# Writing out the four attention batches of a one-core transformer block, in place of a loop on the engines

## The chip, the core and the metric

The kernel runs on one core of a Trainium2 chip. The metric is the device time of one launch in microseconds (us). The core's engines run side by side and meet at semaphores: TensorE (PE in the profile, its weight loads PEld), VectorE (DVE), ScalarE (ACT), GpSimd (POOL) and SyncE (SP, which issues the DMAs).

## The reference

One transformer block in float32 on an input of 4 batches of 1024 tokens by 256 channels: layer norm, causal attention with 16 heads of 16 channels, residual, layer norm, and a feed-forward network (FFN) with low-rank experts, residual.

```python
q = _layernorm((x @ Wq.T).reshape(N, L, H, D).transpose(0, 2, 1, 3), gq, bq)
k = _layernorm((x @ Wk.T).reshape(N, L, H, D).transpose(0, 2, 1, 3), gk, bk)
v = (x @ Wv.T).reshape(N, L, H, D).transpose(0, 2, 1, 3)
scores = jnp.where(causal, jnp.einsum('nhld,nhmd->nhlm', q, k), NEG)
attn = jax.nn.softmax(scores, axis=-1)
out = jnp.einsum('nhlm,nhmd->nhld', attn, v).transpose(0, 2, 1, 3).reshape(N, L, EMB)
x = x + out @ Wo.T + bo
x = x + ffn(_layernorm(x))
```

## The kernel before, in words

The attention is cut into 16 *units*: unit n = 4b + g is batch b (0 to 3) and head group g (0 to 3, four heads each). A unit is 12 *steps*, e = 0 to 11. A step is one pair of a block of 512 queries and a block of 128 keys.

Work of several units is interleaved. In a step of unit n, PE does these things in a written order (`slots`, L524):

- the scores of unit n (`score_pair`, matmuls at L471), which ACT turns into exponentials (L662);
- the scores of unit n+1 for the row maxima (`max_pair`, L431, and the causal mask, L441), which DVE reduces (L915);
- the products of unit n's probabilities with v (`pv_step`, L489), the transposes back (`u_round`, L383), which DVE normalises (`normalise`, L929 and L932);
- the transposes of q and k of unit n+2 (`qk_turn`), and the q, k, v products of units n+2 and n+3 (`qkv_round`, L402);
- in units with g = 1, the transposes of the next batch's normalised x (`x_round`, L383).

All these results go into seven PSUM banks (`ring`). A planner that runs while the program is built hands them out: `take` (L365) gives the bank that its model of PE, ACT and DVE frees first, and has PE wait (`free`, L361) until the last reader of that bank is done. Scores and maxima come in pairs of two banks, so a pair has two such waits ahead of its first matmul. A unit has 20 pairs of scores and 20 pairs of maxima. Every bank is noted under the section it was planned for (`section`, `bank`), so that the readers on ACT and DVE find it.

The batches are run by `batches` (L206), on each of the five engines for itself:

- steps 0 to 3 of unit 0 are written out ahead of the loop (`ROT = 4`);
- a loop on the engine (`Fori`, L209) runs three times. Its body is unit 4b from step 4 on, units 4b+1 to 4b+3, and steps 0 to 3 of unit 4b+4. So the loop's back edge lies between steps 3 and 4 of units 4 and 8, and its exit between steps 3 and 4 of unit 12;
- the rest of unit 12 and units 13 to 15 are written out behind the loop.

In the loop the batch number sits in a register. The semaphore counts that an engine waits for are worked out from it by register instructions; where one instruction needs two waits, one sits on such a register instruction. In the parts that are written out the counts are constants; there one of the two waits sits on an instruction that only waits.

One body serves three batches, so the banks must stand the same at its start and at its end. PE sees to that at the end of every stretch that ends at step 3: it waits for the readers of all seven banks.

```python
                if hi == ROT:
                    for i in range(BANKS):
                        free(i)
```

Behind the attention stands the FFN (`mixture`), with a loop of its own (L1121).

Of the kernel before, what the change touches and what calls it, by code (L numbers as in the profile page):

```python
# [98 lines left out]
X_ROUNDS = EC * QB  # L99
ROT = 4  # L100
P_RING = 4
# [12 lines left out]
def attention(nc, sems, spill, x, w_qkv, affine_in, w_attn, b_attn, w_xa, attn, ident, x_in, w_out_hi, w_out_lo, w_xa_hi, w_xa_lo, bias_out):  # L114
# [5 lines left out]
    with ctx:  # L120
# [84 lines left out]

        def batches(eng, slots):  # L206

            slots(0, 0, 0, ROT, first=True)
            with eng.Fori(0, B - 1) as b:  # L209
                for g in range(GROUPS):  # L210
                    slots(b, g, ROT if g == 0 else 0, NSTEP)
                slots(b + 1, 0, 0, ROT)
            for g in range(GROUPS):
                slots(B - 1, g, ROT if g == 0 else 0, NSTEP)

        def next_units(b, g):

            last = isinstance(b, int) and b == B - 1
            return [not last or g + i < GROUPS for i in (1, 2, 3)]

        def ends(b, g, back=0):

            return isinstance(b, int) and b * GROUPS + g == UNITS - 1 - back

        def section(b, g):

            return (b if isinstance(b, int) else "loop", g)

# [29 lines left out]
        def split_turned(eng, n, half):  # L258
            cols = slice(half * BANK, (half + 1) * BANK)
            eng.wait_ge(affine, QB * n + half + 1)  # L260
            if not (isinstance(n, int) and n == 0):
                eng.wait_ge(spilled[half], SPILL_INC * n)
            eng.sem_inc(exp_seen, 1)
            eng.tensor_copy(turned_hi[:, cols], turned[:, cols]).then_inc(hi_done, 1)
            eng.wait_ge(hi_done, QB * n + half + 1)
            eng.tensor_tensor(turned_lo[:, cols], turned[:, cols], turned_hi[:, cols].bitcast(F32),
                                    ALU.subtract).then_inc(split_done, 1)

        @block.sync
        def _(sp):  # L270
# [6 lines left out]
            def spill_rows(n, half):  # L277

                sp.wait_ge(split_done, QB * n + half + 1)
                if not (isinstance(n, int) and n == 0):  # L280
# [30 lines left out]

            def slots(b, g, lo, hi, first=False):
                n = b * GROUPS + g
                n1, n2, _ = next_units(b, g)
                for e in range(lo, hi):
# [5 lines left out]
                    if e == ROT and g == 0 and isinstance(b, int) and b == B - 1:  # L321
                        sp.wait_ge(x_turned, X_ROUNDS * B)
                        sp.dma_start(x_in[:, BT:2 * BT, :], x[0]).then_inc(block_loaded, 16)
# [31 lines left out]
            store_maxima(0, 0, 0)  # L355
            batches(sp, slots)

        @block.tensor
        def _(pe):
# [163 lines left out]

            def slots(b, g, lo, hi, first=False):  # L524
# [3 lines left out]
                turns_x = g == 1 and not (isinstance(b, int) and b == B - 1)  # L528
                where = section(b, g)
                for e in range(lo, hi):  # L530
                    maxes = list(max_pairs_of_step(e)) if n1 else []
# [68 lines left out]
        def _(act):  # L600
# [19 lines left out]
            def store_qkv(n, g, r, where):  # L620
                act.wait_ge(qkv_ready, QKV_ROUNDS * n + r + 1)
                if r == 0 and not (isinstance(n, int) and n == 0):
                    act.wait_ge(scaled, n)
# [12 lines left out]
            def store_turned(n, half, where):  # L636

                act.wait_ge(qk_turned, QB * n + half + 1)
                if not (isinstance(n, int) and n == 0):
                    act.wait_ge(split_done, QB * n + half - 1)  # L640
# [25 lines left out]

            def slots(b, g, lo, hi, first=False):
# [3 lines left out]
                more = not (isinstance(b, int) and b == B - 1)  # L671
                turns_x = g == 1 and more
                where = section(b, g)
                for e in range(lo, hi):
                    for i in range(len(step_pairs(e))):
# [52 lines left out]
            store_max(0, 0, ("prologue", 0))  # L728
            batches(act, slots)
            store_u(UNITS - 1, 1)  # L730

        @block.gpsimd
        def _(pool):
# [39 lines left out]
            def split_max(n, qb):  # L773
# [7 lines left out]
                src = src[:].rearrange("p t h -> p h t")  # L781
                if not (isinstance(n, int) and n == 0):
                    pool.wait_ge(max_turned, QB * (n - 1) + qb + 1)
# [14 lines left out]

            def slots(b, g, lo, hi, first=False):
                n = b * GROUPS + g  # L800
                n1, n2, n3 = next_units(b, g)
                for e in range(lo, hi):
                    if e == 0:
# [22 lines left out]
            split_max(0, 0)  # L826
            batches(pool, slots)

        @block.vector
        def _(dve):  # L830
# [9 lines left out]
            def tiles_of(b):  # L840

                return BT if isinstance(b, int) and b == B else TT

            def x_stats(b, tiles):
                if tiles_of(b) == BT:
                    dve.wait_ge(block_x1_done, 2)
                elif tiles[0] == 0 and not (isinstance(b, int) and b == 0):
                    dve.wait_ge(x_loaded, 16 * (b + 1))
# [57 lines left out]
            def reduce_pair(n, m, where):  # L906
# [3 lines left out]
                for parity in range(2):  # L910
                    dve.wait_ge(max_scores[parity], NMAX * n + m + 1)
                    if parity == 0 and m in (0, NMAX0) and not (isinstance(n, int) and n == 0):
                        dve.wait_ge(max_lo, QB * (n - 1) + qb + 1)
# [20 lines left out]

            def slots(b, g, lo, hi, first=False):
                n = b * GROUPS + g
                n1, n2, n3 = next_units(b, g)
                more = not (isinstance(b, int) and b == B - 1)
                turns_x = g == 1 and more
                where = section(b, g)  # L940
                for e in range(lo, hi):
                    maxes = list(max_pairs_of_step(e)) if n1 else []
# [73 lines left out]
            merge_max(0)  # L1016
            batches(dve, slots)
            normalise(UNITS - 1, B - 1, GROUPS - 1, 1, "end")
# [645 lines left out]
```

## Time and profile before

| | |
|---|---|
| Time of the kernel before, median of 3 runs | 1024.6 us (1023.56 to 1032.15) |
| Time of the profiled execution | 1034.77 us |
| Span of its records, first to last instruction | 1033.0 us |
| TensorE clock granted over the span | 0.941 of full speed |
| Attention / FFN in the span | to about 668 us / from there on |

In the profile a line such as "242.52 0.80 PE L471 MATMUL ring<-q_t,k_t ... x2 [5.30 <-issue]" is: start in us, time in us, engine, line of the code, operation, what it writes and reads, how many in a row, and in brackets how long the engine was idle before it and what ended that. "issue" means that nothing that the profile shows held it. PEclk is the granted TensorE clock as a share of 2.4 GHz; the two levels are 1.0 (2.4 GHz) and 0.5 (1.2 GHz).

### The profile page before, as it was taken

To read this page: it belongs to the slowest core of one execution; us is meant where nothing else is said; L and a number is where in the kernel's file an instruction comes from. 1 tells how busy PE (TensorE), PEld (TensorE's weight loads), DVE (VectorE), ACT (ScalarE), POOL (GpSimd) and SP (SyncE) were. 2 spreads that over 40 slices of the span, in tenths; PEclk is the share of its full clock that TensorE was granted. 3 is DMA by queue.
4 is the path that set the end of the run, shared out by engine and by line. 5 is a ranking of instruction groups with operands and counts; after the bars stand their busy time and mean duration, and the time that the engine had idled before them with its cause. 6 is when DMAs were issued, how large, how long until landed. Compare 5 with 4: busy or idle time off the path is not lost. (4 is left out here: it accounts for less than half of the span.)

```text
span 1033.0 us, 21589 instructions
## 1 busy us (share of the span) xinstructions
PE 923.3 (89%) x7072; PEld 640.1 (62%) x7072; DVE 682.8 (66%) x1412; ACT 564.4 (55%) x1208; POOL 353.6 (34%) x413
## 2 busy tenths in 40 slices
PE   1679899997899997899989998879999999999996
PEld 1645555554555554555555543468888988889885
DVE  7487977766978776968775866364656466565542
ACT  2316567665567665666755756734444444444453
POOL 5204324333334522333431431222433424334232
PEclk9867999998999998999996989969999999999999
DMA  1371432452443353253254250040011010110000
GB/s 71 83 163 56 112 92 49 110 125 62 106 99 73 80 133 96 65 124 90 45 137 93 62 116 2 20 151 21 1 62 62 0 61 0 61 61 0 22 21 22
DMA packets 37203, 72.48 MB, mean 70 GB/s; under 512 B 5488, under 2 KB 6896, under 8 KB 36848
## 3 DMA queue, kind: packets, MB, share of 16 engines
q1 hardware_dynamic: 37104, 71.21, 27.0%
q8 instruction: 56, 0.92, 0.4%
q14 instruction: 43, 0.35, 0.1%
HBM read 37.64 MB, written 29.36 MB: 65 GB/s over the span
## 5 line engine op out<-in xcount | busy, mean ns | idle before, releaser
L915 DVE TENSOR_REDUCE maxima<-ring 128x1 f32<-128x512 f32 (+3 forms) x640 | 368.3, 629 | 121.9 <-PE ring L441 69.5
L662 ACT ACTIVATE prob<-ring 128x512 f32<-128x512 f32 (+2 forms) x640 | 306.6, 565 | 141.3 <-PE ring L471 140.6
L796 POOL TENSOR_SCALAR_AFFINE_SELECT prob<-prob 128x512 f32<-128x512 f32 x128 | 81.7, 639 | 312.2 <-ACT prob L662 312.1
L431 PE MATMUL ring<-k_t,q_t 48*128 48x512 f32 (+3 forms) x768 | 149.8, 414 | 33.9 <-ACT prob L662 19.9
L471 PE MATMUL ring<-q_t,k_t 64*128 64x512 f32 (+3 forms) x768 | 154.0, 427 | 18.2 <-issue 10.9
L1433 POOL TENSOR_TENSOR h<-h 128x512 f32<-128x512 f32 x64 | 83.0, 1297 | 215.0 <-ACT h L1355 215.0
L489 PE MATMUL u_ps<-prob,v_one 128*32 128x512 f32 (+3 forms) x1536 | 153.3, 518 | 1.0 <-ACT u_sb L647 0.5
L1559 DVE TENSOR_TENSOR h_lo<-h,h_hi 128x512 fp32r<-128x512 f32 x64 | 54.5, 851 | 125.2 <-ACT h_hi L1362 125.2
L431 PEld LDWEIGHTS ring<-k_t,q_t 48*128 48x128 f32 x768 | 75.4, 200 | 85.5 <-ACT prob L662 54.5
L471 PEld LDWEIGHTS ring<-q_t,k_t 64*128 64x128 f32 x768 | 70.9, 194 | 77.4 <-issue 40.1
L1351 ACT ACTIVATE h<-h_ps,bias_in 128x512 f32<-128x512 f32 x64 | 44.0, 688 | 107.4 <-PE h_ps L1249 107.4
L489 PEld LDWEIGHTS u_ps<-prob,v_one 128*32 128x32 f32 x1536 | 41.4, 113 | 66.8 <-issue 41.2
L402 PE MATMUL ring<-w_hi,xt_hi 128*128 128x192 f32 x256 | 76.8, 300 | 0.0
L1273 PE MATMUL y_ps<-w_out_hi,h_hi 128*128 128x256 f32 x256 | 74.3, 290 | 2.3 <-DVE h_lo L1559 2.3
L402 PE MATMUL ring<-w_lo,xt_hi 128*128 128x192 f32 x256 | 72.4, 283 | 0.0
L1273 PE MATMUL y_ps<-w_out_lo,h_hi 128*128 128x256 f32 x256 | 72.2, 282 | 0.0
L1362 ACT ACTIVATE h_hi<-h 128x512 fp32r<-128x512 f32 x64 | 40.5, 632 | 58.0 <-POOL h L1433 58.0
L1273 PE MATMUL y_ps<-w_out_hi,h_lo 128*128 128x256 f32 x256 | 72.0, 281 | 0.0
L402 PE MATMUL ring<-w_hi,xt_lo 128*128 128x192 f32 x256 | 72.0, 281 | 0.0
L441 PE MATMUL ring<-causal,select 64*128 64x128 bf16 (+2 forms) x768 | 59.1, 233 | 0.0
L625 ACT ACTIVATE raw<-ring 128x256 f32<-128x256 f32 x64 | 24.7, 385 | 54.0 <-PE ring L402 51.0
L402 PEld LDWEIGHTS ring<-w_hi,xt_hi 128*128 128x128 f32 x256 | 51.2, 200 | 4.5 <-issue 1.9
(178 smaller groups left out, 1727.7 us busy)
## 6 DMA issues: line engine op xcount, KB each, us to landing
spill_dram<-turned_hi SPq DMA_DIRECT2D x64, 256.0 KB, 3.5
q_t<-spill_dram SPq DMA_DIRECT2D x64, 192.0 KB, 3.8
k_t<-spill_dram SPq DMA_DIRECT2D x64, 192.0 KB, 4.4
spill_dram<-turned_lo SPq DMA_DIRECT2D x64, 128.0 KB, 3.3
y_dram<-y_sb SPq DMA_DIRECT2D x16, 256.0 KB, 2.0
a_in<-attn SPq DMA_DIRECT2D x7, 512.0 KB, 3.2
f_x_in<-x_dram SPq DMA_DIRECT2D x7, 512.0 KB, 3.9
x_work<-x_dram SPq DMA_DIRECT2D x3, 1024.0 KB, 5.0
```

What stands on the lines that cost most here:

```text
L402: last = nc.tensor.matmul(to[:, i * 3 * HW:(i + 1) * 3 * HW], a[:, c, tok], w[:, c, g, :], start=t == 0, stop=t == len(terms) - 1)
L431: last = nc.tensor.matmul(to[parity][:, i * w:(i + 1) * w], q_t[rows, g % 2, slab, qt * P:(qt + 1) * P], k_t[rows, g % 2, slab, k0:k0 + w] ...
L441: last = nc.tensor.matmul(ends, select[rows, half, :], causal[rows, 0:wide].unsqueeze(1).broadcast_to([ROWS, many, wide]), start=False, st ...
L471: last = nc.tensor.matmul(to[parity][:, c * w:(c + 1) * w], k_t[rows, g % 2, slab, kt * P:(kt + 1) * P], q_t[rows, g % 2, slab, q0:q0 + w] ...
L489: last = nc.tensor.matmul(u_ps[2 * D * h:2 * D * (h + 1), BANK - w:BANK], v_one[:, g, kt, h, :], prob[:, e % P_RING, h % 2, h // 2, 0:w], ...
L662: nc.scalar.activation(prob[:, e % P_RING, parity, s0:s1, 0:w], bank(where, "scores", 2 * pair + parity)[:, 0:(s1 - s0) * w].rearrange("p ...
L796: nc.gpsimd.affine_select(out=tile, in_=tile, compare_op=ALU.is_ge, fill=0.0, base=0, pattern=[[0, HG], [1, P]], channel_multiplier=-1).th ...
L915: nc.vector.tensor_reduce(maxima[qb][:, slot - KPB * qb, h0:h0 + 2 * many - 1:2], bank(where, "max", 2 * m + parity)[:, 0:many * w].rearra ...
L1273: last = nc.tensor.matmul(y_ps[j][:, t, :], a[:, i % 2, tok], w[:, i, :], start=i == t == m == 0, stop=i == FC - 1 and t == 1 and m == 2, ...
L1351: nc.scalar.activation(h1[:, i % 2, :], h_ps[i % 2][:], ACT.Relu, bias=bias_in[:, i:i + 1]).then_inc(h1_done, 1)
L1433: nc.gpsimd.tensor_tensor(h[:, i % 2, :], h1[:, i % 2, :], h2[:, i % 2, :], ALU.add).then_inc(h_added, 1)
L1559: nc.vector.tensor_tensor(h_lo[:, i % 2, :], h[:, i % 2, :], h_hi[:, i % 2, :].bitcast(F32), ALU.subtract).then_inc(h_lo_done, 1)
```

## The change

`batches` becomes an ordinary loop of the program that builds the kernel. All 16 units are written out one after the other, each with steps 0 to 11, under section names of their own. There is no `Fori` in the attention, no register for the batch, and no wait for all seven banks behind step 3; the planner runs on through all units. The work of every unit stays the same, and so does its order within a step. The FFN keeps its loop. Lines of the changed kernel are 5 lower on PE (L471 is L466 there).

```diff
-ROT = 4
...
-        def batches(eng, slots):
-
-            slots(0, 0, 0, ROT, first=True)
-            with eng.Fori(0, B - 1) as b:
+        def batches(slots):
+
+            for b in range(B):
                 for g in range(GROUPS):
-                    slots(b, g, ROT if g == 0 else 0, NSTEP)
-                slots(b + 1, 0, 0, ROT)
-            for g in range(GROUPS):
-                slots(B - 1, g, ROT if g == 0 else 0, NSTEP)
+                    slots(b, g)
...
         def section(b, g):
 
-            return (b if isinstance(b, int) else "loop", g)
+            return b, g
...
-            def slots(b, g, lo, hi, first=False):
+            def slots(b, g):
+                first = b == g == 0
                 n = b * GROUPS + g
...
-                    if e == ROT and g == 0 and not isinstance(b, int):
+                    if e == 4 and g == 0 and b < B - 1:
                         sp.wait_ge(x_turned, X_ROUNDS * (b + 1))
                         sp.dma_start(x_in[:].rearrange("p (h t) e -> p h t e", h=QB),
-                                     x[bass.ds(QB * b + QB, QB)].rearrange("h p t e -> p h t e")
+                                     x[QB * b + QB:QB * b + 2 * QB].rearrange("h p t e -> p h t e")
                                      ).then_inc(x_loaded, 16)
...
-                if hi == ROT:
-                    for i in range(BANKS):
-                        free(i)
...
-            batches(pe, slots)
+            batches(slots)
```

The first place is PE between steps 3 and 4 of unit 4. Before, this is the loop's back edge; L383 is `u_round`, L367 the waits for banks, L471 step 4's first scores.

```order
L383 MATMUL ring<-ident,u_sb 128x128 [waits exp_done]
L383 MATMUL ring<-ident,u_sb 128x128 x3
L367 REGISTER_ALU
L367 REGISTER_ALU [waits exp_done]
L367 ISA [waits exp_done]
L367 REGISTER_ALU [waits max_reduced]
L367 ISA [waits max_reduced]
L367 REGISTER_ALU [waits max_reduced] x2
L209 REGISTER_ALU [waits attn_done]
L209 COMPARE_AND_BRANCH
```

After, at the same place (L378 is `u_round`, L466 the scores, L426 the maxima):

```order
L378 MATMUL ring<-ident,u_sb 128x128 [waits exp_done,u_stored]
L378 MATMUL ring<-ident,u_sb 128x128 x3
L466 MATMUL ring<-q_t,k_t 128x512 [waits exp_done,max_reduced,max_rows1]
L466 MATMUL ring<-q_t,k_t 128x512
L426 MATMUL ring<-k_t,q_t 128x512 [waits exp_done,max_reduced,qk_rows1]
L426 MATMUL ring<-k_t,q_t 128x512
```

The seven waits for every bank's last reader and the branch are gone; step 4's first pair waits for its own two banks.

The second place is PE in step 8 of unit 2, inside the loop before. Each first matmul of a pair needs two waits (`exp_done` counts ACT's exponentials, `max_reduced` DVE's maxima).

```order
L383 MATMUL ring<-ident,u_sb 128x128 x3
L367 REGISTER_ALU
L367 REGISTER_ALU [waits exp_done]
L471 MATMUL ring<-q_t,k_t 128x512 [waits max_reduced]
L471 MATMUL ring<-q_t,k_t 128x512
L367 REGISTER_ALU
L367 ISA [waits exp_done]
L431 MATMUL ring<-k_t,q_t 128x384 [waits max_reduced]
L431 MATMUL ring<-k_t,q_t 128x384
```

After:

```order
L378 MATMUL ring<-ident,u_sb 128x128 x3
L466 MATMUL ring<-q_t,k_t 128x512 [waits max_reduced,exp_done]
L466 MATMUL ring<-q_t,k_t 128x512
L426 MATMUL ring<-k_t,q_t 128x384 [waits max_reduced,exp_done]
L426 MATMUL ring<-k_t,q_t 128x384
```

The register instructions between the matmuls are gone. Both waits now stand ahead of the matmul; the one named first stands on an instruction that only waits and that this list doesn't show by itself.

## Rows read from the trace of the kernel before

**Rows 1.** The page's head and its first part: busy time, share, instructions.

```profile
span 1033.0 us, 21589 instructions
PE 923.3 (89%) x7072; PEld 640.1 (62%) x7072; DVE 682.8 (66%) x1412; ACT 564.4 (55%) x1208; POOL 353.6 (34%) x413
```

**Rows 2.** Busy time by stretch: units 4, 6, 8 and 12, with the columns' names.

```profile
core 0: us, PE busy (x) PEld busy (x) DVE busy (x) ACT busy (x) POOL busy (x), PEclk, DMA share, GB/s
227.33:270.01 42.68, 36.41 (x310) 21.27 (x307) 29.07 (x63) 24.29 (x56) 13.35 (x18) 0.88 0.41 102
309.75:344.40 34.65, 32.72 (x310) 18.90 (x306) 26.36 (x50) 23.70 (x56) 13.45 (x18) 1.00 0.41 94
...
379.05:420.33 41.28, 34.35 (x310) 20.27 (x307) 29.10 (x63) 23.98 (x56) 13.38 (x18) 0.92 0.41 105
529.41:572.25 42.84, 39.74 (x310) 23.20 (x306) 26.71 (x50) 24.45 (x56) 13.36 (x18) 0.80 0.37 89
```

**Rows 3.** Timeline around step 4 of unit 4; PE's first scores there in units 8, 12.

```profile
236.56 0.66 PE L383 MATMUL ring<-ident,u_sb 128*128 128x128 f32 x4
...
238.28 0.42 DVE L932 TENSOR_TENSOR attn<-ring,rden 128x256 f32 x1
...
242.52 0.80 PE L471 MATMUL ring<-q_t,k_t 64*128 64x512 f32 x2 [5.30 <-issue]
...
243.87 0.69 DVE L915 TENSOR_REDUCE maxima<-ring 128x1 f32<-128x512 f32 x1 [5.16 <-PE ring L431]
...
394.52 0.80 PE L471 MATMUL ring<-q_t,k_t 64*128 64x512 f32 x2 [5.59 <-issue]
...
541.06 0.49 PE L471 MATMUL ring<-q_t,k_t 64*128 64x512 f32 x2 [1.76 <-DVE attn L932]
```

**Rows 4.** Instructions of line L209: PE's branch; ns least, median, most; first, last start.

```profile
L209 PEldq COMPARE_BRANCH  x3: 83/3499/3791, 238.8 to 540.9; - x3
```

**Rows 5.** Timeline of PE, steps 8 to 10: unit 6 in the loop, then unit 12.

```profile
333.16 0.50 PE L471 MATMUL ring<-q_t,k_t 64*128 64x512 f32 x2
...
336.35 0.45 PE L471 MATMUL ring<-q_t,k_t 64*128 64x384 f32 x2
...
337.44 0.50 PE L431 MATMUL ring<-k_t,q_t 48*128 48x512 f32 x2 [0.24 <-ACT prob L662]
...
339.73 0.39 PE L471 MATMUL ring<-q_t,k_t 64*128 64x256 f32 x2
...
560.78 0.50 PE L471 MATMUL ring<-q_t,k_t 64*128 64x512 f32 x2
...
564.11 0.45 PE L471 MATMUL ring<-q_t,k_t 64*128 64x384 f32 x2
...
565.29 0.50 PE L431 MATMUL ring<-k_t,q_t 48*128 48x512 f32 x2 [0.34 <-ACT prob L662]
...
567.58 0.39 PE L471 MATMUL ring<-q_t,k_t 64*128 64x256 f32 x2
```

**Rows 6.** Timeline of PE, start of steps 0 and 4: unit 7 in the loop, unit 13.

```profile
344.40 0.50 PE L471 MATMUL ring<-q_t,k_t 64*128 64x512 f32 x2
...
354.13 0.50 PE L471 MATMUL ring<-q_t,k_t 64*128 64x512 f32 x2
...
572.25 0.50 PE L471 MATMUL ring<-q_t,k_t 64*128 64x512 f32 x2
...
582.32 0.50 PE L471 MATMUL ring<-q_t,k_t 64*128 64x512 f32 x2
```

**Rows 7.** Busy time by stretch: unit 6, steps 4 to 7.

```profile
319.49:333.16 13.67, 12.42 (x102) 6.82 (x102) 10.98 (x20) 10.46 (x22) 5.82 (x7) 1.00 0.19 40
```

**Rows 8.** Busy time by stretch: units 1 and 5, which transpose x; unit 1's idle PE.

```profile
115.29:158.00 42.71, 37.84 (x327) 22.21 (x324) 33.48 (x70) 26.57 (x62) 13.40 (x18) 0.92 0.33 76
270.01:309.75 39.74, 35.28 (x326) 20.72 (x322) 33.20 (x70) 26.46 (x62) 13.45 (x18) 1.00 0.34 81
...
124.16 1.09 PE L383 MATMUL ring<-ident,x_work 128*128 128x128 f32 x8 [1.32 <-DVE maxima L915]
```

More of the change, by code:

```diff
@@ L204, in attention @@
         block = ctx.enter_context(nc.Block())
[L206 to L209 removed]
+        def batches(slots):
+            for b in range(B):
                 for g in range(GROUPS):
[L211 to L214 removed]
+                    slots(b, g)
         def next_units(b, g):
[L218 to L219 removed]
+            return [b * GROUPS + g + i < UNITS for i in (1, 2, 3)]
         def ends(b, g, back=0):
[L223 removed]
+            return b * GROUPS + g == UNITS - 1 - back
         def section(b, g):
[L227 removed]
+            return b, g
         def bank(where, use, i):
@@ L260, in split_turned @@
             eng.wait_ge(affine, QB * n + half + 1)
-            if not (isinstance(n, int) and n == 0):
+            if n:
                 eng.wait_ge(spilled[half], SPILL_INC * n)
@@ L279, in spill_rows @@
                 sp.wait_ge(split_done, QB * n + half + 1)
-                if not (isinstance(n, int) and n == 0):
+                if n:
                     sp.sem_inc(rows_seen, 1)
@@ L522, in out_project, with slots @@
                 last.then_inc(out_ready, 1)
-            def slots(b, g, lo, hi, first=False):
+            def slots(b, g):
+                first = b == g == 0
                 n = b * GROUPS + g
@@ L527, in slots @@
                 g1, g2, g3 = (g + 1) % GROUPS, (g + 2) % GROUPS, (g + 3) % GROUPS
-                turns_x = g == 1 and not (isinstance(b, int) and b == B - 1)
+                turns_x = g == 1 and b < B - 1
                 where = section(b, g)
-                for e in range(lo, hi):
+                for e in range(NSTEP):
                     maxes = list(max_pairs_of_step(e)) if n1 else []
@@ L621, in store_qkv @@
                 act.wait_ge(qkv_ready, QKV_ROUNDS * n + r + 1)
-                if r == 0 and not (isinstance(n, int) and n == 0):
+                if r == 0 and n:
                     act.wait_ge(scaled, n)
@@ L638, in store_turned @@
                 act.wait_ge(qk_turned, QB * n + half + 1)
-                if not (isinstance(n, int) and n == 0):
+                if n:
                     act.wait_ge(split_done, QB * n + half - 1)
@@ L670, in slots @@
                 g1, g2, g3 = (g + 1) % GROUPS, (g + 2) % GROUPS, (g + 3) % GROUPS
-                more = not (isinstance(b, int) and b == B - 1)
+                more = b < B - 1
                 turns_x = g == 1 and more
                 where = section(b, g)
-                for e in range(lo, hi):
+                for e in range(NSTEP):
                     for i in range(len(step_pairs(e))):
@@ L781, in split_max @@
                 src = src[:].rearrange("p t h -> p h t")
-                if not (isinstance(n, int) and n == 0):
+                if n:
                     pool.wait_ge(max_turned, QB * (n - 1) + qb + 1)
@@ L797, in mask_step, with slots @@
                                         pattern=[[0, HG], [1, P]], channel_multiplier=-1).then_inc(masked, 1)
-            def slots(b, g, lo, hi, first=False):
+            def slots(b, g):
+                first = b == g == 0
                 n = b * GROUPS + g
                 n1, n2, n3 = next_units(b, g)
-                for e in range(lo, hi):
+                for e in range(NSTEP):
                     if e == 0:
@@ L846, in x_stats @@
                     dve.wait_ge(block_x1_done, 2)
-                elif tiles[0] == 0 and not (isinstance(b, int) and b == 0):
+                elif tiles[0] == 0 and b:
                     dve.wait_ge(x_loaded, 16 * (b + 1))
@@ L911, in reduce_pair @@
                     dve.wait_ge(max_scores[parity], NMAX * n + m + 1)
-                    if parity == 0 and m in (0, NMAX0) and not (isinstance(n, int) and n == 0):
+                    if parity == 0 and m in (0, NMAX0) and n:
                         dve.wait_ge(max_lo, QB * (n - 1) + qb + 1)
@@ L933, in normalise, with slots @@
                                         rden[:].unsqueeze(3).broadcast_to([P, KPB, HG, D]), ALU.mult).then_inc(attn_done, 1)
-            def slots(b, g, lo, hi, first=False):
+            def slots(b, g):
+                first = b == g == 0
                 n = b * GROUPS + g
                 n1, n2, n3 = next_units(b, g)
-                more = not (isinstance(b, int) and b == B - 1)
+                more = b < B - 1
                 turns_x = g == 1 and more
                 where = section(b, g)
-                for e in range(lo, hi):
+                for e in range(NSTEP):
                     maxes = list(max_pairs_of_step(e)) if n1 else []
```

17 lines of the change are left out of this document (9 added, 8 removed).

## The prediction, made before the changed kernel was run

> **What bounds the kernel now.** I read the page first, then the busy time cut unit by unit, then the timeline at the places where a unit was longer than its neighbours. PE is busy for 89% of the span [rows 1]. In a unit inside the loop's body, PE is busy for 32.72 of 34.65 us at full clock, while DVE has 26.36 and ACT 23.70 (the stretch from 309.75 in [rows 2]). So PE sets the pace, and its waits are the only slack: 1.93 us in such a unit.
>
> The units that hold a seam of the loop stick out. Units 4 and 8 hold the back edge and unit 12 the exit, and they take 42.68, 41.28 and 42.84 us for the same PE work (310 matmul records in each) [rows 2]. The timeline says where the time goes. In unit 4 PE ends its transposes at 237.22 and does its next matmul at 242.52, idle for 5.30 us. DVE finishes the last read that PE waits for at 238.70. From there on PE is in its branch, whose two taken cases took 3.50 and 3.79 us; the case that was not taken, at the exit, took 0.083 us [rows 3, 4]. In unit 8 the hole is 5.59 us, in unit 12, with only the drain in it, 1.76 us [rows 3]. DVE sits idle with PE (5.16 us), so nothing is done in the meantime [rows 3]. Behind each hole PE also runs at the lower of its two clock levels for a while: the mean granted clock is 0.88, 0.92 and 0.80 in these units and 1.00 in unit 6 [rows 2].
>
> **What the change takes away.** Without a loop there is no drain of all banks, no branch, and the first pair of step 4 waits for its own banks as it does in units 5 to 7. The planner's choice matters only there: I compared which bank each take follows, and of the 90 takes of a unit it differs in 13 in units 4 and 8 alone, where it becomes that of unit 6. So I price these three units at unit 6's length [rows 2]: 42.68 - 34.65 = 8.03 for unit 4, 41.28 - 34.65 = 6.63 for unit 8, 42.84 - 34.65 = 8.19 for unit 12. Together that is 22.85 us. Of that 5.30 + 5.59 + 1.76 = 12.65 is the holes themselves. The other 10.20 is what follows them, mostly the low clock: 2.73, 1.04 and 6.43.
>
> The other four engines lose their branches and register instructions too. They stand idle at the seam anyway, so I price that at nothing. The work that would cover it is PE's: wherever PE is behind, theirs is hidden. The DMA of the next x keeps its place in step 4 and its wait; SP issues the same list.
>
> **What the change adds.** The same code, written out, is not quite as fast. The trace shows it, since units 12 and 13 are written out already. Steps 8 and 9 take 336.35 - 333.16 = 3.19 and 339.73 - 336.35 = 3.38 us in the loop (unit 6), and 564.11 - 560.78 = 3.33 and 567.58 - 564.11 = 3.47 us written out (unit 12, by then at full clock) [rows 5]. That is 0.14 + 0.09. In step 9 one wait shows it by itself: the pair of maxima that waits for ACT is held for 0.24 us in the loop and 0.34 written out [rows 5]. Steps 0 to 3 take 354.13 - 344.40 = 9.73 us in the loop (unit 7) and 582.32 - 572.25 = 10.07 written out (unit 13, the same PE work up to there): 0.34 more [rows 6]. Steps 10 and 11 cost nothing: 344.40 - 339.73 = 4.67 us, and 572.25 - 567.58 = 4.67 [rows 5, 6].
>
> My reading: in the loop, the wait that comes last tends to sit on the matmul itself, and the earlier one on a register instruction that is needed anyway. Written out, the late one sits on an instruction of its own, and the matmul starts some 0.09 us later behind it. Queued behind the waiting pair is the rest of PE's list, and behind PE both ACT and DVE, so a held pair delays everything unless another engine is late anyway.
>
> For steps 4 to 7 there is no clean row: unit 12 runs them at the low clock, unit 13 lacks a round of products. From below I take 0, since DVE carries its largest share here (10.98 of 13.67 us [rows 7]) and a stretch that DVE sets isn't made longer by a later PE. From above I take the rate of the measured steps: 0.57 us for the 24 pairs of steps 0 to 3 and 8 to 11, less the four of steps 10 and 11, is 0.0285 a pair; steps 4 to 7 have 16 pairs, 0.46 us. I take 0.15, nearer to the lower end, since PE has 12.42 of 13.67 busy and DVE is the engine it waits for at such places. A unit then costs 0.14 + 0.09 + 0.34 + 0.15 = 0.72 us more, between 0.57 and 1.03. From step 4 of unit 0 to step 3 of unit 12 these are 12 units: 8.6 us, between 6.8 and 12.4.
>
> **The sum.** Against the profiled execution's own time: 1034.77 - 22.85 + 8.6 = 1020.5. That execution is 10.2 us above the median of the timed runs, and 2.6 above the slowest of them. I can't see their clock. A hole above 5 us is followed by the low clock both times it occurs, so I keep these two terms. The exit's hole is small, and the same kind of hole elsewhere is followed by the low clock only sometimes: PE is idle for 1.32 us in unit 1 and the unit runs at 0.92 of the clock, 42.71 us; unit 5 has the same work and stays at 1.00, 39.74 us [rows 8]. So for the timed runs I take half of the exit's 6.43 us, 3.2. That gives 12.65 + 2.73 + 1.04 + 3.2 = 19.6 us gained, 8.6 lost, 11.0 in all: 1024.6 - 11.0 = 1013.6 us.
>
> **A rule weighed against the trace.** The term of 22.85 us holds two taken branches on PE of 3.50 and 3.79 us [rows 4]. The Trainium skill (Advanced Engine Details and Errata, Control Flow Timing) gives a compare-and-branch as about 108 ns. By that figure the loop would cost almost nothing here, the gain would be 7.1 us smaller, and the time 1020.7. The trace agrees for the branch that isn't taken and disagrees for PE's two taken ones by a factor of over 30; the measurement decides, and I leave this no chance of its own.
>
> **The rivals.**
>
> Rival 1 is that the longer waits are hidden. With the seams gone, ACT and DVE may have the bank free sooner, so that a late start of PE costs little. For it: steps 10 and 11 show no cost. Against it: the steps of units 12 and 13 were measured at full clock and do show one. Then the gain is 19.6 us: 1005.0.
>
> Rival 2 is that the clock gives less. Either the timed runs lose little clock at the exit (3.2 us less gained), or units 5 and 9 now fall to the low clock at their 1.32 us hole as unit 1 did (42.71 - 39.74 = 2.97 us each, 5.9 us in all). For it: PE's waits there get a little longer. Against it: unit 5 kept the clock with the same work. With 5.9 us more the time is 1019.5; with both, 1022.7.
>
> Rival 3 is that the waits outweigh the loop, and the kernel gets slower. Place: every pair of PE in the 12 units that leave the loop. Price: 0.09 us each, as the wait of step 9 shows. If each of the 40 pairs of a unit were held, that is 3.6 us a unit, 43 us in 12 units, and 1048. It turns to slower from 19.6 / 12 / 0.09 = 18 held pairs a unit. For it: all pairs get the new wait. Against it: the measured cost of steps 0 to 3 and 8 to 11 is that of about 6 held pairs out of 24.
>
> For a change that doesn't do what it says I see no room: in the order of the changed kernel the branch and the drain are gone from PE.
>
> **How the numbers follow.** My forecast, 1013.6, has 0.64, with its own range of 1009 to 1018: the waits at one of their ends (1.8 us less or 3.8 more) or the exit's clock at one of its own (3.2 either way), and part of the other. Rival 1 has 0.16, rival 2 0.16, rival 3 0.04. A measurement of this kernel can tell about 1% from no change, that is 10.2 us, or a time of 1014.4. My forecast lies just beyond that; of its 0.64 I give 0.40 to faster and 0.24 to within 1%. Faster: 0.40 + 0.16 = 0.56. Within 1%: 0.24 + 0.16 = 0.40. Slower: 0.04. The range is 1004 to 1021: it takes in rival 1 and most of rival 2 and leaves out the slower end.
>
> **What would show it.** In the profile of the changed kernel, units 4, 8 and 12 at full clock should take about 35.4 us, with no idle PE above 0.5 us between steps 3 and 4. Units 2, 3, 6, 7, 10 and 11 should grow from 34.65 to about 35.4, between 35.2 and 35.7; steps 8 and 9 should read 3.33 and 3.47. If they stay at 34.65, rival 1 is right; if they go to 36.5 and above, rival 3's mechanism is at work. I would be wrong outright if a new hole stood between steps, if a unit without a seam ran at the low clock in every execution, or if the FFN, which isn't touched, moved by more than its clock does.

## The result, and the profile after

The changed kernel takes 1015.93 us (median of 12 runs, 1013.36 to 1018.57), the kernel before 1023.76 us in the same comparison (12 runs, 1019.16 to 1032.42). The ratio is 0.9909, with a 95% interval of 0.9883 to 0.9935: 9.3 us less, between 6.7 and 12.0. The two medians themselves lie 7.8 us apart, inside this interval. The forecast was 1013.6, with a range of 1004 to 1021. The profiled execution took 1015.82 us.

The head of the page of the changed kernel, which answers to [rows 1]:

```profile
span 1014.1 us, 19908 instructions
...
PE 908.1 (90%) x7072; PEld 635.9 (63%) x7072; DVE 684.4 (67%) x1412; ACT 564.1 (56%) x1208; POOL 353.5 (35%) x413
```

PE is busy for 15 us less with the same 7072 matmuls, and the granted clock over the span is 0.960 where it was 0.941: the same pair of scores took 0.80 us behind the jump back of unit 4, at the low clock, and 0.49 at the exit, at the high one [rows 3]. 1681 instructions are gone. That is the difference of 2412 register instructions fewer and 754 more that only wait, 559 of these on PE (the small rest are moves and branches). None of them counts as busy time.

Busy time by stretch, for units 4, 5, 6, 8, 12 and 14 of the changed kernel, as in [rows 2, 8]:

```profile
core 0: us, PE busy (x) PEld busy (x) DVE busy (x) ACT busy (x) POOL busy (x), PEclk, DMA share, GB/s
225.71:260.88 35.17, 32.91 (x311) 19.39 (x307) 29.26 (x63) 23.82 (x56) 13.43 (x18) 1.00 0.49 122
260.88:304.23 43.35, 37.99 (x327) 22.71 (x324) 33.59 (x70) 26.66 (x62) 13.40 (x18) 0.92 0.33 74
304.23:339.40 35.17, 32.94 (x311) 19.39 (x307) 26.58 (x50) 23.82 (x56) 13.45 (x18) 1.00 0.38 91
374.57:409.77 35.20, 32.93 (x311) 19.41 (x308) 29.27 (x63) 23.81 (x56) 13.44 (x18) 1.00 0.46 122
520.48:555.67 35.19, 32.94 (x311) 19.41 (x308) 26.57 (x50) 23.81 (x56) 13.44 (x18) 1.00 0.44 108
586.82:622.83 36.01, 30.05 (x254) 14.25 (x250) 25.29 (x48) 21.23 (x46) 8.16 (x13) 0.91 0.14 25
```

Units 4, 8 and 12 went from 42.68, 41.28 and 42.84 us [rows 2] to 35.17, 35.20 and 35.19, at full clock. They now read like unit 6, and unit 6 itself went from 34.65 to 35.17: the written-out waits cost 0.52 us here. Unit 5 is new: it kept the clock before (39.74 us at 1.00 [rows 8]) and loses it now (43.35 us at 0.92). Unit 1 is the other way round: 42.71 us at 0.92 before [rows 8], 40.36 at 1.00 now.

The timeline at the three old seams, step 4 of units 4, 8 and 12, with the transposes ahead of the first:

```profile
235.18 0.66 PE L378 MATMUL ring<-ident,u_sb 128*128 128x128 f32 x4
235.76 0.50 PE L466 MATMUL ring<-q_t,k_t 64*128 64x512 f32 x2
...
236.69 0.49 PE L466 MATMUL ring<-q_t,k_t 64*128 64x512 f32 x2 [0.18 <-DVE maxima L910]
...
384.63 0.50 PE L466 MATMUL ring<-q_t,k_t 64*128 64x512 f32 x2
...
530.53 0.50 PE L466 MATMUL ring<-q_t,k_t 64*128 64x512 f32 x2
```

Where 5.30, 5.59 and 1.76 us of idle PE stood [rows 3], the first scores follow the transposes without a gap, and the second pair waits 0.18 us for DVE, as it does in unit 6.

PE in unit 6, first the starts of steps 0 and 4, then steps 8 to 10; these answer to [rows 5, 6]:

```profile
304.23 0.50 PE L466 MATMUL ring<-q_t,k_t 64*128 64x512 f32 x2
...
314.28 0.50 PE L466 MATMUL ring<-q_t,k_t 64*128 64x512 f32 x2
...
327.93 0.50 PE L466 MATMUL ring<-q_t,k_t 64*128 64x512 f32 x2
...
331.25 0.44 PE L466 MATMUL ring<-q_t,k_t 64*128 64x384 f32 x2
...
332.44 0.49 PE L426 MATMUL ring<-k_t,q_t 48*128 48x512 f32 x2 [0.33 <-ACT prob L655]
...
334.72 0.51 PE L466 MATMUL ring<-q_t,k_t 64*128 64x256 f32 x4
```

Steps 8 and 9 take 331.25 - 327.93 = 3.32 and 334.72 - 331.25 = 3.47 us (3.19 and 3.38 before). Steps 0 to 3 take 10.05 us (9.73 before). Steps 4 to 7 take 327.93 - 314.28 = 13.65 us, and 13.67 before [rows 7]: nothing. The maxima of step 9 are held 0.33 us, where the loop held them 0.24 [rows 5].

Holes are left in the attention that have nothing to do with the loop's seams. Two of them matter here. The first row is in unit 5, the second at the start of unit 14:

```profile
269.76 1.06 PE L378 MATMUL ring<-ident,x_work 128*128 128x128 f32 x8 [1.23 <-DVE maxima L910]
...
589.89 0.44 PE L426 MATMUL ring<-k_t,q_t 48*128 48x128 f32 x4 [2.56 <-DMA k_t<-spill_dram]
```

After the first one unit 5 falls to the low clock. In the second one PE waits for the rows of unit 15; in the profile of before the same wait was 1.16 us:

```profile
605.08 0.44 PE L431 MATMUL ring<-k_t,q_t 48*128 48x128 f32 x4 [1.16 <-DMA k_t<-spill_dram]
```

### The profile page after: what moved, and what is told of

Its sections match the earlier page's. It is cut to its first block and busy times, and to the rows that moved or that the text cites. A ratio compares the mean times of both kernels' runs of the same rounds, so it can differ in the third digit from the quotient of the medians.

```text
span 1014.1 us, 19908 instructions
## 1 busy us (share of the span) xinstructions
PE 908.1 (90%) x7072; PEld 635.9 (63%) x7072; DVE 684.4 (67%) x1412; ACT 564.1 (56%) x1208; POOL 353.5 (35%) x413
## 5 line engine op out<-in xcount | busy, mean ns | idle before, releaser
L426 PE MATMUL ring<-k_t,q_t 48*128 48x512 f32 (+3 forms) x768 | 146.6, 400 | 43.2 <-ACT prob L655 29.6
L466 PE MATMUL ring<-q_t,k_t 64*128 64x512 f32 (+3 forms) x768 | 150.6, 417 | 6.0 <-ACT prob L655 3.2
L484 PE MATMUL u_ps<-prob,v_one 128*32 128x512 f32 (+3 forms) x1536 | 149.1, 506 | 1.0 <-ACT u_sb L640 0.4
L426 PEld LDWEIGHTS ring<-k_t,q_t 48*128 48x128 f32 x768 | 76.1, 194 | 91.3 <-ACT v_one L619 23.5
L466 PEld LDWEIGHTS ring<-q_t,k_t 64*128 64x128 f32 x768 | 69.8, 189 | 64.9 <-issue 29.3
```

The source lines that it names most:

```text
L426: last = nc.tensor.matmul(to[parity][:, i * w:(i + 1) * w], q_t[rows, g % 2, slab, qt * P:(qt + 1) * P], k_t[rows, g % 2, slab, k0:k0 + w] ...
L466: last = nc.tensor.matmul(to[parity][:, c * w:(c + 1) * w], k_t[rows, g % 2, slab, kt * P:(kt + 1) * P], q_t[rows, g % 2, slab, q0:q0 + w] ...
L484: last = nc.tensor.matmul(u_ps[2 * D * h:2 * D * (h + 1), BANK - w:BANK], v_one[:, g, kt, h, :], prob[:, e % P_RING, h % 2, h // 2, 0:w], ...
```

## The experiments

The ratios are to the kernel before, run beside each group on the same chip; its medians there were 1026.11 (e1 to e4), 1024.22 (e5 to e8) and 1028.69 us (e9, e10).

### e1: the late wait on the matmul

The changed kernel, with the two waits of a pair written in the other order, so that the wait for the second bank, which comes last, is on the matmul itself and the earlier one on the instruction that only waits. `pair=True` is given by the scores and the maxima.

```diff
-            def free(i):
-
-                for done, count in readers[i]:
+            def free(i, pair=False):
+
+                held.extend(readers[i])
+                readers[i] = ()
+                if not pair:
+                    release()
+
+            held = []
+
+            def release():
+
+                for done, count in reversed(held):
                     pe.wait_ge(done, count)
-                readers[i] = ()
...
+                held.clear()
...
```

> The changed kernel with one thing moved: where a pair of PE has two banks to wait for, the wait for the second bank is written first, so that it sits on the matmul itself and the other one on the instruction that only waits. Theory (the price of writing out is the late wait on an instruction of its own): units 2, 3, 6, 7, 10 and 11 fall from 35.17 us to about 34.65 (34.5 to 34.8), steps 8 and 9 read 3.19 and 3.38 again, and the kernel is 6 to 8 us faster than the changed kernel, ratio to the kernel before 0.984 (0.981 to 0.988). Rival (the price is the longer code itself, for example fetching it): the units stay at 35.17 and the ratio at 0.991.

Measured: 1004.84 us, ratio 0.9794 (0.9767 to 0.9821). The windows of units 6 and 14 (columns as above):

```profile
297.25:331.88 34.63, 32.71 (x310) 18.92 (x306) 26.54 (x50) 23.72 (x56) 13.48 (x18) 1.00 0.42 94
...
575.69:607.14 31.45, 27.25 (x254) 13.05 (x250) 25.27 (x48) 21.04 (x46) 8.16 (x13) 1.00 0.14 28
```

PE at the starts of steps 8 and 9 of unit 6, and step 9's held maxima:

```profile
320.58 0.50 PE L477 MATMUL ring<-q_t,k_t 64*128 64x512 f32 x2
...
323.83 0.45 PE L477 MATMUL ring<-q_t,k_t 64*128 64x384 f32 x2
...
324.92 0.50 PE L436 MATMUL ring<-k_t,q_t 48*128 48x512 f32 x2 [0.24 <-ACT prob L666]
```

No wait, bank or matmul was added or taken away, and the unit is back at 34.63 us, the maxima of step 9 at 0.24. So the 0.52 us of a written-out unit are the place of the late wait and nothing else of the written-out form. The traces show it pair by pair: of the held pairs of unit 6, six of seven in the loop and eight of nine here start 0.05 us after the read that they waited for has ended; seven of eight in the changed kernel start 0.14 to 0.15 us after it. From 0.9909 to 0.9794 is 12 us, more than the rows of units 0 to 13 give (8 us: nine units by 0.54, three with g = 1 by 0.73, 0.84 in units 0 and 13). Part of the rest is the clock: in these two profiles units 5 and 14 ran at the high level in 39.63 and 31.45 us here and took 43.35 and 36.01 in the changed kernel.

### e2: the drain kept

The changed kernel, with PE again waiting for all seven banks at the end of step 3 of units 4, 8 and 12; no loop.

```diff
+                    if e == 3 and g == 0 and b:
+                        for i in range(BANKS):
+                            free(i)
```

> The changed kernel with the wait for all seven banks put back behind step 3 of units 4, 8 and 12, and no loop. Theory (the seam is drain, branch and low clock, each with its share): PE is idle for 1.5 to 2 us at the three places, as at the exit before, where 5.3 to 5.6 us stood with the branch; 5 us more than the changed kernel without a fall of the clock, up to 12 with it; ratio to the kernel before 0.997 (0.994 to 1.003). Rival (all of the seam is the branch, the drain is hidden): units 4, 8 and 12 stay at 35.2 us and the ratio at 0.991.

Measured: 1020.25 us, ratio 0.9940 (0.9913 to 0.9966). The first scores of step 4 in units 4, 8 and 12:

```profile
236.83 0.50 PE L466 MATMUL ring<-q_t,k_t 64*128 64x512 f32 x2 [1.58 <-DVE attn L930]
...
386.01 0.50 PE L466 MATMUL ring<-q_t,k_t 64*128 64x512 f32 x2 [1.80 <-DVE attn L930]
...
533.44 0.50 PE L466 MATMUL ring<-q_t,k_t 64*128 64x512 f32 x2 [1.69 <-DVE attn L930]
```

The windows of these three units:

```profile
225.10:261.70 36.60, 32.37 (x310) 19.37 (x306) 29.40 (x63) 23.59 (x56) 13.43 (x18) 1.00 0.48 117
...
374.08:410.88 36.80, 32.37 (x310) 19.38 (x306) 29.39 (x63) 23.58 (x56) 13.42 (x18) 1.00 0.42 116
521.62:558.32 36.70, 32.37 (x311) 19.37 (x308) 26.71 (x50) 23.58 (x56) 13.44 (x18) 1.00 0.45 104
```

A drain is a hole of 1.6 to 1.8 us and makes a unit 1.4 to 1.6 us longer, 4.5 us for three (the ratios of the two kernels lie 3 us apart, less than their intervals). None of these three holes was followed by the low clock. So the drain is the small part of a seam that jumps back: the jump is the large one.

### e3: the loop, with the late wait aside

The kernel before with e1's exchange of the two waits. In the loop this puts the late wait on the register instruction and the early one on the matmul. The edit is e1's, in the kernel before:

```diff
-                for done, count in readers[i]:
...
+                for done, count in reversed(held):
                     pe.wait_ge(done, count)
...
```

> The kernel before, with its loop, and the order of the two waits of a pair turned round, so that the late one sits on the register instruction. Theory (where the late wait sits decides, loop or no loop): units 2, 3, 6 and 7 grow from 34.65 us to between 35.0 and 35.3, ratio to the kernel before 1.005 (1.003 to 1.008). Rival (in a loop the place doesn't matter, the price comes with the written-out code): 34.65 us, ratio 1.000.

Measured: 1030.12 us, ratio 1.0036 (1.0011 to 1.0061). The window of unit 6:

```profile
306.50:341.47 34.97, 32.85 (x311) 18.99 (x307) 26.38 (x50) 23.69 (x56) 13.45 (x18) 1.00 0.41 93
```

Its maxima of step 9:

```profile
334.50 0.50 PE L441 MATMUL ring<-k_t,q_t 48*128 48x512 f32 x2 [0.32 <-ACT prob L673]
```

The same exchange that took 0.54 us from a written-out unit (35.17 to 34.63) puts 0.32 on a unit of the loop (34.65 to 34.97), and the maxima of step 9 are held 0.32 us instead of 0.24. The mechanism works in both directions and with a loop as well as without; its price in the loop is about 60% of that outside. Part of the difference stands in the trace: behind a late wait on a register instruction PE starts 0.13 us after the read has ended, not 0.14 to 0.15, and two of unit 6's eight held pairs still start after 0.05 and 0.08 us. How much of it that explains is open.

### e4: a loop on PE alone

The kernel before, with the attention written out on SP, ACT, DVE and POOL; PE alone keeps its loop, and its drains.

```diff
+            if eng is not nc.tensor:
+                looped[0] = True
+                for b in range(B - 1):
+                    for g in range(GROUPS):
+                        slots(b, g, ROT if g == 0 else 0, NSTEP)
+                    slots(b + 1, 0, 0, ROT)
+                looped[0] = False
...
```

> The kernel before with the loop on PE alone; ACT, DVE, POOL and SP have their batches written out, with the same banks. Theory (the other engines' branches and register instructions cost nothing, since PE's seam outlasts them): the holes of PE stay at 5.3 to 5.6 us at units 4 and 8, units 2 and 6 stay within 0.1 us of 34.65, ratio to the kernel before 1.000 (0.997 to 1.003). Rival (the seam is in part a matter of all five engines): the holes shrink by over 1 us, ratio 0.995 or less. The written-out ACT may cost a little, since it too gets a wait on an instruction of its own (0.06 us at each step): up to 0.3 us a unit, ratio 1.003.

Measured: 1030.79 us, ratio 1.0049 (1.0016 to 1.0082). PE's first scores of step 4 in units 4, 8 and 12:

```profile
238.03 0.79 PE L483 MATMUL ring<-q_t,k_t 64*128 64x512 f32 x2 [5.12 <-issue]
...
394.85 0.79 PE L483 MATMUL ring<-q_t,k_t 64*128 64x512 f32 x2 [5.34 <-issue]
...
541.52 0.50 PE L483 MATMUL ring<-q_t,k_t 64*128 64x512 f32 x2 [1.72 <-DVE attn L944]
```

The windows of units 4 and 8:

```profile
223.05:269.19 46.14, 40.25 (x311) 23.36 (x308) 29.31 (x63) 24.43 (x56) 13.45 (x18) 0.78 0.39 94
...
379.64:421.04 41.40, 34.69 (x310) 20.48 (x307) 29.21 (x63) 24.21 (x56) 13.46 (x18) 0.92 0.44 103
```

The holes are at most 0.25 us shorter than with five loops [rows 3], and the low clock stands behind both long ones. The seams were PE's; the branches of the other four engines were hidden, which the prediction priced at nothing. Hidden is not free: in the kernel before, DVE did its next instruction 2.96 and 2.97 us after its own two jumps back in the attention (238.39 to 241.35 us in the first), and 0.24 us after those in the FFN. No run takes the loop from PE and leaves it on DVE, so what this would cost without PE's own jump isn't shown.

The kernel is 5 us slower than the one before all the same. A plain unit is not longer (unit 6 takes 34.61 us); the granted clock of its runs is lower, 0.945 in the median beside 0.950, and why is open.

### e5: the FFN written out too

```diff
-            with eng.Fori(0, NB // 2 - 1) as pair:
+            for pair in range(NB // 2 - 1):
```

> The FFN's loop is written out too, on every engine; the attention is as in the changed kernel. My theory: what a seam costs is the jump back to code that has to be fetched again (11 packets of instructions in each pass of the attention's loop, and the next step's first matmul only after 3.5 to 3.8 us), with the engines running dry before it. The FFN's loop fetches nothing while it runs and its taken branch on PE takes 0.23 to 0.24 us, so writing it out gives nothing that can be measured: ratio to the kernel before 0.991, as the changed kernel has (0.987 to 0.996), the FFN's stretch within 2 us of what it was. Rival: any loop on the engines costs its exit and entries; then the FFN's stretch is shorter by some us and the ratio is 0.985 or below. A second rival: the longer code has to be fetched, and the FFN's stretch becomes longer, ratio 0.995 or above.

Measured: 1017.21 us, ratio 0.9926 (0.9900 to 0.9952): no gain over the changed kernel. The stretch from unit 15 to the end, in e5:

```profile
621.29:1013.40 392.11, 368.74 (x2289) 314.52 (x2285) 207.50 (x474) 187.21 (x327) 135.00 (x115) 0.97 0.11 37
```

and in the changed kernel:

```profile
622.83:1014.10 391.27, 367.62 (x2289) 313.46 (x2285) 205.82 (x474) 186.79 (x327) 134.69 (x115) 0.97 0.10 37
```

So a loop is not dear as such. What tells the two loops apart in the trace of before is PE's branch of the FFN's loop (L1121; least, median, most ns), beside 3499 and 3791 ns at the attention's [rows 4]:

```profile
L1121 PEldq COMPARE_BRANCH  x3: 83/229/240, 786.0 to 957.5; - x3
```

and the DMA queue that brings instructions (packets, MB, share of 16 engines). Its row for one pass of the attention's loop, 243 to 384 us of the trace of before:

```profile
q8 instruction: 11, 0.18, 0.6%
```

and for the FFN written out, 795 to 870 us of e5:

```profile
q8 instruction: 4, 0.07, 0.4%
```

In the kernel before, the same 75 us of the FFN show no such packet, which I read as code that is held. The attention's loop fetches 0.18 MB in every pass. The changed kernel fetches about as much from 243 to 384 us without a jump, and PE's holes above 0.3 us there end on reads of ACT and DVE:

```profile
q8 instruction: 10, 0.16, 0.5%
```

So a straight run of code came in without PE waiting. At the jump back PE waited, and a packet came in meanwhile: the row of that queue for 238.7 to 242.4 us of the trace of before, the first branch:

```profile
q8 instruction: 1, 0.02, 1.9%
```

There is one in the second branch too (390.6 to 394.5 us). By the Trainium skill (Runtime: NRT & Kernel Launch, Instruction fetch mechanics) an engine streams its instructions ahead in order, and a taken branch to code outside the pages that it holds has to fetch that page before it goes on. The trace agrees: 3.50 and 3.79 us where code is fetched in every pass, 0.23 and 0.24 where none is. Each of these two packets took only 1.0 to 1.1 us. That fetching fills the whole of the 3.5 us and more is my reading of the two loops side by side; no run changed the size of a loop by itself.

### e6: one jump back less

The kernel before with `Fori(0, B - 2)`: the loop runs over two batches and is left at unit 8; the rest is written out.

```diff
-            with eng.Fori(0, B - 1) as b:
+            with eng.Fori(0, B - 2) as b:
...
-            for g in range(GROUPS):
-                slots(B - 1, g, ROT if g == 0 else 0, NSTEP)
+            for b in (B - 2, B - 1):
+                for g in range(GROUPS):
+                    slots(b, g, ROT if b == B - 2 and g == 0 else 0, NSTEP)
```

> The kernel before with one pass of the attention's loop less: the loop runs over two batches, and the other steps are written out, so that one jump back (the one at unit 8) is gone, while the one at unit 4 and the exit stay (the exit moves to unit 8). My theory: one seam is gone, 6 to 8 us with its low clock, and four more units have their waits written out at 0.52 us each (2.1 us): 4 to 6 us less, ratio 0.995 (0.991 to 0.999). Unit 12 takes 35.2 us in the profile, unit 8 as long as the exit's unit took before, within the clock's spells. Rival: the seams cost once, not each (the first or the last of them carries the loss): ratio 1.000 or more, and a unit at a seam that stays becomes longer.

Measured: 1019.26 us, ratio 0.9938 (0.9911 to 0.9965). Units 4, 6, 8 and 12:

```profile
226.37:268.01 41.64, 34.95 (x310) 20.67 (x306) 29.07 (x63) 24.14 (x56) 13.37 (x18) 0.92 0.41 104
310.67:345.31 34.64, 32.74 (x310) 18.90 (x306) 26.35 (x50) 23.70 (x56) 13.44 (x18) 1.00 0.39 94
379.97:416.53 36.56, 32.39 (x310) 19.16 (x307) 29.33 (x63) 23.60 (x56) 13.38 (x18) 1.00 0.48 119
527.25:562.41 35.16, 32.91 (x310) 19.40 (x307) 26.55 (x50) 23.79 (x56) 13.43 (x18) 1.00 0.46 107
```

Each part of the sum stands in one row here: a jump back that stays (unit 4, 41.64), a unit of the loop (34.64), the exit with its drain (36.56) and a written-out unit (35.16). The seams' costs are paid one by one. The exit's hole is 1.76 us as before, and this time the clock didn't fall behind it.

### e7 and e8: the same on ScalarE, and fewer waits

e7 is e1 with the two waits of ScalarE's first exponential exchanged as well. e8 is e7 without those waits of PE's that an earlier one covers.

```diff
-                if i == 0:
-                    act.wait_ge(pv_done, NSTEP * n + e + 1)
...
+                    if i == 0 and parity == 0:
+                        act.wait_ge(pv_done, NSTEP * n + e + 1)
```

```diff
-                    pe.wait_ge(done, count)
+                    if seen.get(done, 0) < count:
+                        seen[done] = count
+                        pe.wait_ge(done, count)
```

> The kernel with the late wait on the matmul (e1), and on ScalarE the same exchange: at a step's first exponential the wait for the scores, which comes last, is written ahead of the one for the bank of the product before, so that it stands on the activation itself. My theory: a wait that comes last costs less on the working instruction than on an instruction of its own (0.145 against 0.053 us on PE; 0.096 against 0.036 us on ScalarE), and ScalarE is on the chain of steps 4 to 7 and 10 to 11, where its start follows the scores: a plain unit goes from 34.63 to some 34.3 us (6 steps of 0.06 us), 12 to 14 units give 4 to 5 us at most, ratio 0.975 (0.972 to 0.980). Rival: ScalarE's start is not on the path in most steps (PE is ahead of it by a step), so a plain unit stays at 34.63 within 0.05 and the ratio at 0.979.

> e7, and PE leaves out the waits for banks that an earlier wait of PE's own for the same semaphore already covers. My theory: only the place of the wait that ends last counts, and one that is met long before costs next to nothing (some 0.01 us of PE's queue, hidden behind the matmul before): plain units as in e7 within 0.05 us, ratio within 0.003 of e7's. Rival: each wait on an instruction of its own costs PE's queue time; then plain units fall by 0.2 us or more, and the ratio by 0.003 or more.

Measured: 1004.56 us, ratio 0.9806 (0.9776 to 0.9837), and 1005.09 us, ratio 0.9805 (0.9774 to 0.9835). The window of unit 6 in e7:

```profile
298.09:332.56 34.47, 32.71 (x311) 18.93 (x308) 26.46 (x50) 23.69 (x56) 13.47 (x18) 1.00 0.42 93
```

and in e8:

```profile
298.75:333.22 34.47, 32.73 (x311) 18.93 (x307) 26.47 (x50) 23.68 (x56) 13.47 (x18) 1.00 0.41 95
```

ScalarE's exchange gives 0.16 us a unit, half of what I expected; over 13 units that is 2 us, and the intervals can't tell that from none. e8 changes nothing in a unit: the number of waits on PE doesn't matter here, only where the last one stands.

### e9 and e10: the loads behind the rows of unit 15

In unit 13 the three loads of the output projection go from step 6 to the end of step 8, behind the fetch of rows that is issued there: e9 in the changed kernel, e10 on top of e8.

```diff
-                    if e == 6 and ends(b, g, 2):
...
+                    if e == 8 and ends(b, g, 2):
+                        sp.wait_ge(scaled, UNITS)
+                        sp.dma_start(w_out_raw, w_attn).then_inc(out_loaded, 16)
...
```

> The changed kernel with one edit on SyncE: the three loads of the output projection (its weights, 256 KB and 136 KB, and its bias, 128 KB) are issued in unit 13 behind the rows of unit 15 (end of step 8) and not ahead of them (step 6). PE waits at the start of unit 14 for these rows, 2.56 us in the changed kernel's profile and 1.16 us in the one before, and two spells of the low clock follow there. My theory: the rows come earlier by about what the three loads take from the DMA engines, the wait at unit 14's start is under 1 us, unit 14 falls from 36.0 us to 32 to 34, and the ratio to the kernel before is 0.988 (0.984 to 0.992). Rival: the rows' own spill and fetch set their time (the wait for the scores at step 8 is what SyncE is late for); then the wait stays above 2 us and the ratio at 0.991.

> The three edits together: the late wait on PE's matmul and on ScalarE's activation, the covered waits of PE's left out (e8), and the three loads behind the rows of unit 15 (e9). My theory: plain units at 34.47 us as in e8, unit 14 at 31.5 to 33 us where e8 had 34.97 and its kin 37.24, so some 2 to 4 us less than e8: ratio 0.977 (0.974 to 0.980). Rival: as in e9, the rows are not late through the loads; then unit 14 stays at 35 us or more and the ratio at 0.9805.

Measured: 1014.16 us, ratio 0.9876 (0.9846 to 0.9906), and 1004.65 us, ratio 0.9787 (0.9755 to 0.9819). In e9, PE's hole at the start of unit 14:

```profile
586.90 0.44 PE L426 MATMUL ring<-k_t,q_t 48*128 48x128 f32 x4 [1.47 <-DMA k_t<-spill_dram]
```

and the window of that unit:

```profile
584.93:622.08 37.15, 32.74 (x254) 15.08 (x251) 25.28 (x48) 21.32 (x46) 8.22 (x13) 0.82 0.16 37
```

I expected the hole to fall below 1 us and unit 14 to 32 to 34. The hole is shorter than the changed kernel's 2.56 us, but unit 14 is not shorter: the clock fell all the same. In e10 the hole was 2.26 us. In the profiles of kernels whose loads stand where they stood it was between 1.13 us (e1) and 2.89 (e8). In the kernels with a loop in the attention it was 1.16 us (before), 1.50 (e6), 2.27 (e3) and 2.61 (e4). So the place of the loads isn't what sets it; my theory falls, and what does set it stays open. The ratios of e9 and e10 can't be told from those of the changed kernel and e8.

## Why the prediction was right, and where its sizes were off

**The bound and the seams.** PE set the pace and the seams were its holes. All three are gone in the profile, at the predicted 12.65 us, and e2, e4 and e6 take a seam apart: about 1.5 us for the drain, 3.4 to 3.8 us for the jump back (the seven taken branches of PE in the kernel before, e3, e4 and e6), nothing for the other engines as long as PE's own jump is the longer one.

**The written-out waits.** The reading was right: the late wait on an instruction of its own costs, and e1 and e3 show it by moving nothing else. The size was too high in the one place without a clean row. Steps 8 and 9 read 3.32 and 3.47 us, as forecast (3.33, 3.47), and steps 0 to 3 came 0.32 longer (0.34 forecast), but steps 4 to 7, put at 0.15, cost nothing, which was the lower bound. Units with g = 1 took 0.61 us more (unit 9, at full clock in both profiles, went from 39.75 to 40.36). The 12 units add up to 0.51 for unit 0, 3 x 0.61, 8 x 0.52 and 0.24 for steps 0 to 3 of unit 12 (9.89 us to the end of its transposes before, 10.13 now): 6.7 us instead of 8.6, at the lower bound of 6.8. A plain unit took 35.17 us, just under the 35.2 that I had named as the least.

**The clock.** This term was mis-sized too. For the timed runs I took 6.97 us (2.73 + 1.04 + 3.2). What is left of the measured 9.3, after 12.65 for the holes and 6.7 for the waits, is 3.4 us; if the timed runs also had the longer hole of unit 14, 2.56 - 1.16 = 1.4 us in the two profiles, it is 4.8. The interval of the ratio makes that uncertain by 2.7. The runs' own clocks point the same way. Those of the kernel before in the groups of e1 to e10 had a median granted clock of 0.950 (48 runs, 0.942 to 0.957), those of the changed one 0.9575 (12 runs, 0.955 to 0.962); in the 48 runs 0.001 of the clock goes with 0.73 us, so 0.0075 is 5.5 us. But the median time of the 48 is 1025.95 us, 2.2 above that of the runs compared here; without that, 3.3 are left. The profiled execution of before, at 0.941, lay below all of the 48, and a term read from it alone was too large.

**The sum.** 11.0 us were forecast; 1.9 more from the cheaper waits and 3.6 less from the clock and the hole in unit 14 together give 9.3. The second of these is what was left over, so that they add up proves nothing. The errors partly cancelled: that the forecast came within 2.3 us is in part luck. The hole in unit 14 stood in no step of the prediction; as it also varies among the kernels with a loop, it can't be put down to the change.

**The rivals.** Rival 1 holds for steps 4 to 7 alone. Rival 2 holds in part: unit 5 fell to the low clock at its 1.23 us hole, as feared, while unit 9 kept it in this execution, and so did unit 1, which had lost it before. The reason that I gave doesn't hold: the hole was 1.32 us before and got shorter, not longer. Rival 3's price was right where a pair is held (0.33 against 0.24 us in step 9), but the 0.52 us of a unit are about six times 0.09, far from the 18 held pairs at which the kernel would have become slower.

**The rule on the branch.** The Trainium skill (Advanced Engine Details and Errata, Control Flow Timing) has 108 ns for a compare-and-branch. PE's branch that isn't taken took 83 ns, the FFN's taken one 229 and 240, the attention's 3499 and 3791. The figure is near the branch that isn't taken, about half of the taken one of the FFN, and far off in the loop whose code is fetched in every pass; with it the forecast would have been 1020.7, and 1015.93 was measured.

## What to carry to other kernels

As far as the two loops here show, a loop on the engines costs where its code is fetched anew in every pass: look at the taken branch in the trace and at the instruction packets per pass before writing a loop out, and leave a loop without them alone (e5). Writing it out changes more than the branch: where an instruction needs two waits, write them so that the one that comes last is on the instruction itself. Here that second edit was worth about as much as the first (ratio 0.9794 with both, 0.9909 with the first alone). And a term of the clock should be read from several executions, not from one.

## What the runs showed of the hardware that I had not expected

The two waits of one instruction are not equal. In the records of these kernels, in the cases where nothing else held PE, its matmul starts 0.05 us after the last reader of a bank has ended when the late wait is on the matmul, and 0.14 to 0.15 us after when it is on an instruction ahead of it that only waits (0.13 when that is a register instruction of the loop); the step 9 rows show the same 0.09 (0.24 and 0.33).

The low clock followed PE's hole every time that it was above 5 us (both back edges of the kernel before, e3's and e4's two each, e6's one). Of holes between 1.1 and 2.9 us some are followed by it and some aren't, whatever their length: the exit's 1.76 us in the kernel before was, the exit's 1.76 us in e6 wasn't; in unit 14 the 1.16 us of the kernel before and the 1.47 of e9 were, the 1.13 us of e1 and the 1.50 of e6 weren't. What decides there stays open, and with it a few microseconds of any single execution.
